# Last layer of a transformer stack: expert results scattered plainly to three planes of rows instead of accumulated into two sums

**Profile.** The page is one execution under the profiler, slowest core; times in us unless marked ns, Lnnn a source line. Parts: engine busy times, 40 slices in busy tenths (PEclk is TensorE's granted clock), DMA queues, the critical chain, the costliest instruction groups (busy, mean ns, idle before and its releaser), DMA issues. The chain is left out here.

```text
span 2082.1 us, 29433 instructions
## 1 busy us (share of the span) xinstructions
PE 1445.4 (69%) x7404; PEld 997.7 (48%) x7404; DVE 1267.7 (61%) x6154; ACT 788.5 (38%) x2507; POOL 486.7 (23%) x846
## 2 busy tenths in 40 slices
PE   4678888888888888844899559842212378455885
PEld 3355555555555555533566348732212368234563
DVE  3267777777777777756455341259879522566443
ACT  0234444444444444410222112158768311253452
POOL 6211121221222111200465200001011023100485
PEclk8689999999999999965899769965555579655897
DMA  4610000000000000042233500200000013700144
GB/s 89 148 65 2 2 2 2 2 2 2 2 2 2 2 2 2 2 125 56 36 48 47 125 0 23 69 0 1 0 0 0 1 51 100 200 1 11 32 56 63
DMA packets 64367, 71.58 MB, mean 34 GB/s; under 512 B 14173, under 2 KB 54091, under 8 KB 64037
## 3 DMA queue, kind: packets, MB, share of 16 engines
q1 hardware_dynamic: 47679, 52.11, 10.0%
q0 software_dynamic: 15424, 16.30, 5.3%
q10 hardware_dynamic: 1102, 1.35, 0.2%
HBM read 56.25 MB, written 13.48 MB: 33 GB/s over the span
## 5 line engine op out<-in xcount | busy, mean ns | idle before, releaser
L957 PE MATMUL ps<-idle 128*128 128x512 bf16 x1536 | 393.1, 383 | 1.6 <-PEq L67 1.6
L929 POOL TENSOR_TENSOR ttt_pz<-ttt_z,g_row 126x64 f32<-126x64 f32 x336 | 119.1, 354 | 630.2 <-DVE ttt_z L1117 623.3
L1012 ACT ACTIVATE ttt_junk_a<-ttt_z 126x65 f32<-126x65 f32 x336 | 87.0, 259 | 431.5 <-DVE ttt_z L1117 431.5
L997 PE MATMUL ps<-ttt_q,ttt_lhs 126*126 126x65 f32 x672 | 143.2, 295 | 103.3 <-ACT ttt_lhs L1019 80.2
L957 PEld LDWEIGHTS ps<-idle 128*128 128x128 bf16 x1536 | 155.3, 110 | 108.0 <-issue 6.8
L997 PEld LDWEIGHTS ps<-ttt_q,ttt_lhs 126*126 126x126 f32 x672 | 100.5, 188 | 183.8 <-ACT ttt_lhs L1019 183.0
L1117 DVE SCALAR_TENSOR_TENSOR ttt_z<-ps,z 126x64 f32<-126x64 f32 x336 | 97.7, 291 | 139.9 <-PE ps L999 139.9
L999 PE MATMUL ps<-ttt_zw,ttt_lhs 126*126 126x65 f32 x672 | 146.6, 300 | 0.3
L1019 ACT ACTIVATE ttt_lhs<-inner,ttt_r 126x126 f32<-126x126 f32 x320 | 128.1, 400 | 5.2 <-DVE ttt_r L1046 0.2
L2464 PE MATMUL ps<-qa_vb,qa_pt 111*111 111x16 bf16 x216 | 24.2, 243 | 147.4 <-ACT qa_pt L2534 147.4
L999 PEld LDWEIGHTS ps<-ttt_zw,ttt_lhs 126*126 126x126 f32 x672 | 100.4, 189 | 32.7 <-DVE ttt_zw L1057 0.5
(11 more groups left out here) (623 smaller groups left out, 3534.5 us busy)
## 6 DMA issues: line engine op xcount, KB each, us to landing
swiglu_w<-in_L_ffn_mlp_w_dram SPq DMA_DIRECT2D x16, 576.0 KB
w<-in_L_ffn_W_dram SPq DMA_DIRECT2D x8, 768.0 KB
swiglu_w<-in_L_ffn_mlp_w_dram SPq DMA_DIRECT2D x2, 2304.0 KB
w<-in_L_ffn_W_dram SPq DMA_DIRECT2D x8, 576.0 KB
gn_w<-in_L_ffn_fc_w_dram SPq DMA_DIRECT2D x16, 288.0 KB, 9.0
gn_w<-in_L_ffn_fc_w_dram SPq DMA_DIRECT2D x1, 4608.0 KB, 26.4
w<-in_L_ffn_W_dram SPq DMA_DIRECT2D x8, 384.0 KB
ttt_rows<-outr SPq DMA_DIRECT2D x102, 5.2 KB
```

The source lines that it names most:

```text
L929: G.tensor_tensor(pz[:, 0:HD], z, g2_row[:, :], ALU.mult).then_inc(pz_ready, 1)
L957: mm(k.ps[:, 1, :], k.idle[:, 0:128], k.idle[:, :], start=True, stop=True)
L997: mm(z_bank, lhs[:, :], q_[:, :], start=True, stop=False)
L1012: nc.scalar.activation(junk_a[:, :], zs[:, 0:HD + 1], ACT.Square, scale=HD ** -0.5, accum_out=v[:, :]).then_inc(v_ready, 1)
```

**Timings so far.**

| what | value |
|---|---|
| median of three runs | 2081.57 us (2081.52 to 2082.36) |
| the profiled execution | 2083.92 us, its span 2082.1 us |
| busy in the span | PE 69%, DVE 61%, ACT 38%, POOL 23% |
| router's DVE operations on 128x30 numbers | 0.17 to 0.24 us each, about 0.04 us between two |
| router's last DVE operation begins; first up-projection begins | 1932.10 us; 1934.24 us |
| first and last scatter begin | 1972.37 us, 2063.44 us |
| last up-projection matmul begins; last down-projection matmuls begin | 2042.88 us; 2054.74 us |
| POOL busy from 1972 to 2038 us | 54.89 of 66 us |
| reading the sums back: issues begin; each issue | 2067.00 us; 0.31 to 0.43 us (four) |
| VectorE's two additions of them | 1.36 us each, from 2073.68 and 2075.08 us |

**Task.**

```python
def _L3_ffn_ref(x, gate_w, gate_b, fc1_w, fc1_b, ln_w, ln_b, fc2_w, fc2_b):   # E = 16, FFN_H = 384, K_SHARED = 1, K_ROUTE = 3
    scores = xf @ gate_w + gate_b
    scores = scores.at[:, :K_SHARED].set(NEG_INF)
    probs = jax.nn.softmax(scores, axis=-1)
    topv, topi = jax.lax.top_k(probs, K_ROUTE)
    combine = combine.at[jnp.arange(T)[:, None], topi].add(topv)
    combine = combine.at[:, :K_SHARED].add(1.0)
    h = jnp.einsum('td,edh->eth', xf, fc1_w) + fc1_b[:, None, :]
    h = gelu(h, approximate=False)
    h = layernorm(h) * ln_w + ln_b
    y = jnp.einsum('eth,ehd->etd', h, fc2_w) + fc2_b[:, None, :]
    out = jnp.einsum('te,etd->td', combine, y)
...
h = h + _L3_ffn_ref(_layernorm(h), ...)
```

**Change tried.** Only the last layer's data change place. The router keeps apart which of a token's three choices (n) a slot holds: its matmuls go to three column ranges by n, and the target row becomes n * 666 + token; each padding slot gets a spare row of its own. The expert stage writes with a plain indirect DMA to `choices` and no longer waits for scatter m-2. All three planes are read back and added. At the start of the program one larger block of zeros is written instead of two.

```diff
 class Sparse:
+        self.choices = nc.dram_tensor(name + "_choices", [top * B * S + tiles * 128, D], F32).ap() if name == "gn" else None
 def slot_router: (kind 3; kind 0 stays)
...
+                    for n in range(K):
+                        for t in range(NT):
+                            pe.wait_ge(laned, NT * n + t + 1)
+                            ins = mm(k.ps[:, 3, n * 2 * T:(n + 1) * 2 * T], lanes[:, t, n, :], marks[:, t, n, :, :].rearrange("p w f -> p (w f)"),
+                                     start=(t == 0), stop=(t == NT - 1))
...
+                if kind == 3:
+                    step(V.tensor_scalar(spare_row[:, :], tile_n, 128.0, lane, ALU.mult, ALU.add))
+                    step(V.tensor_scalar(spare_row[:, :], spare_row[:, :], -1.0, -float(K * B * S), ALU.mult, ALU.add))
                 dve.wait_ge(mapped, 1)
-                step(V.tensor_scalar(t_plus_1[:, :], k.ps[:, 3, 0:T], 1.0, None, ALU.mult))
-                step(V.scalar_tensor_tensor(row[:, :], k.ps[:, 3, T:2 * T], float(NT), t_plus_1[:, :], ALU.mult, ALU.add))
+                    found = k.ps[:, 3, 0:K * 2 * T].rearrange("p (n w f) -> p n w f", n=K, w=2)
+                    step(V.tensor_copy(t_by_n[:, :, :], found[:, :, 0, :]))
+                    step(V.scalar_tensor_tensor(row_by_n[:, :, :], found[:, :, 1, :], float(NT), t_by_n[:, :, :], ALU.mult, ALU.add))
+                    step(V.tensor_reduce(row[:, :], row_by_n[:, :, :].rearrange("p n f -> p f n"), AX.X, ALU.add))
                 V.tensor_scalar(slots.source[:, :], row[:, :], -1.0, 0.0, ALU.add, ALU.max).then_inc(listed, 1)
                 dve.wait_ge(listed, 1)
-                step(V.tensor_scalar(empty[:, :], t_plus_1[:, :], 1.0, 1.0, ALU.min, ALU.subtract))
-                step(V.tensor_scalar(empty[:, :], empty[:, :], spare, None, ALU.mult))
-                step(V.tensor_tensor(slots.target[:, :], slots.source[:, :], empty[:, :], ALU.add))
+                    step(V.tensor_scalar(t_by_n[:, :, :], t_by_n[:, :, :], 1.0, None, ALU.min))
+                    step(V.scalar_tensor_tensor(plane[:, :], t_by_n[:, 2, :], 2.0, t_by_n[:, 1, :], ALU.mult, ALU.add))
+                    step(V.tensor_scalar(empty[:, :], row[:, :], 1.0, 1.0, ALU.min, ALU.subtract))
+                    step(V.tensor_tensor(empty[:, :], empty[:, :], spare_row[:, :], ALU.mult))
+                    step(V.scalar_tensor_tensor(plane[:, :], plane[:, :], float(B * S), empty[:, :], ALU.mult, ALU.add))
+                    step(V.tensor_tensor(slots.target[:, :], slots.source[:, :], plane[:, :], ALU.add))
 def zero_rows:
-        for rows in (k.sparse[0].sums[n], k.sparse[3].sums[n], k.choice_rows[n]):
+        for rows in (k.sparse[0].sums[n], k.choice_rows[n]):
+    sp.dma_start(k.sparse[3].choices[0:2016, :].rearrange("(s t) d -> s t d", t=21), k.zeros[0:96, :].unsqueeze(1).broadcast_to([96, 21, D])).then_inc(k.zeroed, 16)
 def norm_experts:
-        back = [k.sb("gn_back", [R, NT, D], F32, c), k.xn]
+        back = [k.sb(f"gn_back{n}", [R, NT, D], F32, c) for n in range(GN_TOPK - 1)] + [k.xn]
...
-                move_rows(sp, back[0][:, :, :], own_.sums[0][0:B * S, :].rearrange("(p t) d -> p t d", p=R), back_in)
-                move_rows(sp, back[1][:, :, :], own_.sums[1][0:B * S, :].rearrange("(p t) d -> p t d", p=R), back_in)
+                for n in range(GN_TOPK):
+                    move_rows(sp, back[n][:, :, :], own_.choices[n * B * S:(n + 1) * B * S, :].rearrange("(p t) d -> p t d", p=R), back_in)
...
-                        if m >= 2:
-                            pool.wait_ge(own_.sent[(m - 2) % 4], 16 * ((m - 2) // 4 + 1))
-                        pool.indirect_dma_start(own_.sums[m % 2], bass.IndirectOffsetOnAxis(ap=slots.target[:, m:m + 1], axis=0), y[m % 4][:, :], None,
-                                                compute_op=ALU.add).then_inc(own_.sent[m % 4], 16)
+                        pool.indirect_dma_start(own_.choices, bass.IndirectOffsetOnAxis(ap=slots.target[:, m:m + 1], axis=0), y[m % 4][:, :], None
+                                                ).then_inc(own_.sent[m % 4], 16)
...
-                dve.wait_ge(back_in, ROW_INC * 2)
-                for n in range(2):
+                dve.wait_ge(back_in, ROW_INC * GN_TOPK)
+                for n in range(GN_TOPK):
                     V.tensor_tensor(k.h[:, :, :], k.h[:, :, :], back[n][:, :, :], ALU.add).then_inc(added, 1)
```

More of the change, by code:

```diff
@@ L1400, in __init__ @@
         self.token_rows = nc.dram_tensor(name + "_token_rows", [B * S, D + EXP], F32).ap()
-        self.sums = [nc.dram_tensor(f"{name}_sums{n}", [B * S + 128, D], F32).ap() for n in range(2)]
+        self.sums = [nc.dram_tensor(f"{name}_sums{n}", [B * S + 128, D], F32).ap() for n in range(2)] if name == "swiglu" else None
+        self.choices = nc.dram_tensor(name + "_choices", [top * B * S + tiles * 128, D], F32).ap() if name == "gn" else None
         self.rows_out = k.ctx.enter_context(nc.semaphore(name + "_rows_out"))
@@ L1448, in slot_router @@
         pairs = [(t, n) for t in range(NT) for n in range(K)]
+        if kind == 3:
+            spare_row = k.sb(own_.name + "_spare_row", [128, T], F32, c)
+            t_by_n = k.sb(own_.name + "_t_by_n", [128, K, T], F32, c)
+            row_by_n = k.sb(own_.name + "_row_by_n", [128, K, T], F32, c)
+            plane = k.sb(own_.name + "_plane", [128, T], F32, c)
+            lane = k.slot_consts[:, 129 + SW_TILES:130 + SW_TILES]
         with stage(nc, "logits", "dve_done", "act_in", "act_out", "masked", "counted", "gates_ready", "laned", "mapped", "listed") as \
@@ L1473, in _ @@
                 ins.then_inc(counted, 1)
[L1475 to L1479, removed]
+                if kind == 0:
+                    for m, (t, n) in enumerate(pairs):
+                        if n == 0:
+                            pe.wait_ge(laned, t + 1)
+                        ins = mm(k.ps[:, 3, 0:2 * T], lanes[:, t, n, :], marks[:, t, n, :, :].rearrange("p w f -> p (w f)"),
+                                 start=(m == 0), stop=(m == len(pairs) - 1))
+                else:
+                    for n in range(K):
[3 more added lines that the diff above has]
+                                     start=(t == 0), stop=(t == NT - 1))
                 ins.then_inc(mapped, 1)
@@ L1575, in _ @@
                 step.wait()
-                for t in range(NT):
+                if kind == 0:
+                    for t in range(NT):
+                        for n in range(K):
+                            ins = V.tensor_scalar(lanes[:, t, n, :], lane_16[:, :], lane_of[:, t, n:n + 1], None, ALU.is_equal)
+                        ins.then_inc(laned, 1)
+                else:
                     for n in range(K):
-                        ins = V.tensor_scalar(lanes[:, t, n, :], lane_16[:, :], lane_of[:, t, n:n + 1], None, ALU.is_equal)
-                    ins.then_inc(laned, 1)
+                        for t in range(NT):
+                            V.tensor_scalar(lanes[:, t, n, :], lane_16[:, :], lane_of[:, t, n:n + 1], None, ALU.is_equal).then_inc(laned, 1)
                 step(V.tensor_tensor(past[:, :, :], upto_n[0:1, 8:8 + EXP].unsqueeze(1).broadcast_to([1, T, EXP]),
@@ L1583, in _ @@
                 step.start(V.tensor_scalar(slots.expert[:, :], past_n[:, :], float(EXP - 1), None, ALU.min))
+                if kind == 3:
+                    step(V.tensor_scalar(spare_row[:, :], tile_n, 128.0, lane, ALU.mult, ALU.add))
+                    step(V.tensor_scalar(spare_row[:, :], spare_row[:, :], -1.0, -float(K * B * S), ALU.mult, ALU.add))
                 dve.wait_ge(mapped, 1)
-                step(V.tensor_scalar(t_plus_1[:, :], k.ps[:, 3, 0:T], 1.0, None, ALU.mult))
-                step(V.scalar_tensor_tensor(row[:, :], k.ps[:, 3, T:2 * T], float(NT), t_plus_1[:, :], ALU.mult, ALU.add))
+                if kind == 0:
+                    step(V.tensor_scalar(t_plus_1[:, :], k.ps[:, 3, 0:T], 1.0, None, ALU.mult))
+                    step(V.scalar_tensor_tensor(row[:, :], k.ps[:, 3, T:2 * T], float(NT), t_plus_1[:, :], ALU.mult, ALU.add))
+                else:
+                    found = k.ps[:, 3, 0:K * 2 * T].rearrange("p (n w f) -> p n w f", n=K, w=2)
+                    step(V.tensor_copy(t_by_n[:, :, :], found[:, :, 0, :]))
+                    step(V.scalar_tensor_tensor(row_by_n[:, :, :], found[:, :, 1, :], float(NT), t_by_n[:, :, :], ALU.mult, ALU.add))
+                    step(V.tensor_reduce(row[:, :], row_by_n[:, :, :].rearrange("p n f -> p f n"), AX.X, ALU.add))
@@ L1588, in _ @@
                 V.tensor_scalar(slots.source[:, :], row[:, :], -1.0, 0.0, ALU.add, ALU.max).then_inc(listed, 1)
                 dve.wait_ge(listed, 1)
-                step(V.tensor_scalar(empty[:, :], t_plus_1[:, :], 1.0, 1.0, ALU.min, ALU.subtract))
-                step(V.tensor_scalar(empty[:, :], empty[:, :], spare, None, ALU.mult))
```

(10 more changed lines are left out.)

**Effect.** Run time went down by 0.85%.

The kernel after takes 2064.61 us (median, 2064.28 to 2065.83) beside 2081.97 us of the kernel before on the same chip: a ratio of 0.9915, 95% interval 0.9898 to 0.9932. In a second comparison it was 2064.37 us beside 2079.0 us, 0.9928 (0.9914 to 0.9941). The kernel before moves more from one execution to the next (2076.97 to 2084.61 us over all comparisons, median 2080.1 us) than the kernel after (2063.24 to 2065.88 us).

A forecast was written before the change was run, and what follows sets the result against it. The prediction took GpSimd and the scatters, then pairs of scatters waiting for each other's landing, to bound the last expert stage. Terms -5 - 7 + 1.6 + 1.5 + 1.4 = -7.5, about -9 with TensorE's better pace, gave 2072.5 us, range 2065 to 2078.

The forecast's parts named there:

- router: Last layer's router: about ten more or wider VectorE operations at some 0.2 us, of which 1.6 us delay the stage.
- read-back: End of last layer: two more issues and a third plane, about 1.5 us more on the 5.02 us landing.
- third addition: After the last layer's read-back: adding the third plane costs 1.4 us.
- expert stage: Last layer: GpSimd's pace falls to TensorE's level; 6.4 us gained by the rows, counted as 5 us.
- tail: Last layer's end: without waits between scatters, last result leaves and lands sooner, earlier results aren't held up; about 7 us gained.
- the plain scatter's price: Earlier layer, 99 rows: plain scatter held GpSimd 0.998 us against 1.613 us, so GpSimd's pace becomes 3.1 us a unit.
- The rival: Last layer: plain 128-row scatter holds GpSimd as long as an accumulating one; kernel takes 2081 us; no separate chance given.
- two equal paces disturb each other: Last expert stage: reason for counting 5 us gained instead of 6.4 us once GpSimd and TensorE are level.
- a better TensorE pace: Last layer: TensorE a little faster without accumulations in flight, taking the sum from -7.5 to about -9 us.
- the zeros lie far from any wait: Program start: the changed blocks of zeros were given no term in the sum.

**Why the gain was larger than predicted.**

**Main cause of the measured outcome.** A scatter that accumulates held GpSimd for 1.61 us, a plain one of the same 128 rows for 1.03 us, and GpSimd paced the last layer: it took 7.43 us for two units before and 6.19 us after. With the accumulation alone put back, and no waits, the last layer took 168.8 us instead of 154.5 us and the kernel 2079.3 us, about as slow as the kernel before beside it (2080.1 us). So the plain form is worth 14.2 us (168.8 - 154.5, before rounding). The change's own costs, router, read-back and third addition, are 4.2 us. The waits for earlier scatters are worth 2.2 us beside the accumulation (166.7 + 4.2 - 168.8, before rounding) and 2.5 us beside plain scatters (157.0 us with the waits alone put back). The net, -14.2 - 2.2 + 4.2 = -12.2 us, is what the last layer lost between the two traces. Each figure with something put back rests on one trace; where a kernel has two, its last layer repeats within 0.3 us.

**Of the mechanism, the expert stage was forecast rightly and the tail was not.** The prediction took the plain scatter's price from an earlier layer, 0.998 us for 99 rows, and said that GpSimd's pace would become level with TensorE's, 3.1 us a unit. It became 3.10 us, beside TensorE's 3.05 us. The rival, that a plain scatter of 128 rows would hold GpSimd as long as an accumulating one, was wrong: such a scatter measured 1.026 us. In the tail the prediction credited the gain to the dropped waits; most of it came from the shorter hold (below).

**The sizes were too small.** Forecast: 2072.5 us (2065 to 2078), that is 9 us gained; measured 2064.6 us, 17.4 us gained. Of the difference of about 8 us, 3 lie in the last layer and 5 ahead of it. Term by term:

| term, us | forecast | measured |
|---|---|---|
| expert stage, first to last up-projection | -5, and about -1.5 for a better TensorE pace | -7.8 (108.6 to 100.8) |
| tail, last up-projection to the read-back's issue | -7 | -8.6 (24.1 to 15.5) |
| router | +1.6 | +0.9 |
| read-back | +1.5 | +1.9 |
| third addition | +1.4 | +1.4 |
| last layer | -7.5, about -9 | -12.2 |
| everything ahead of the layer | 0 | -7.0 in the first two traces, about -3 between the medians of all executions |

- **Expert stage.** The prediction worked out 6.4 us from the rows and wrote down 5, "since two equal paces disturb each other", which had no row behind it. They didn't disturb each other: TensorE's four units took 12.18 us instead of 12.46 us. The last thirteen units alone went from 46.9 to 39.8 us. The 6.4 us and the 1.5 us for a better pace, 7.9 us together, would have met the measured 7.8 us.
- **Tail.** The prediction said that without the waits the last scatter would land 5.5 us after the last down-projection begins instead of 12.2 us. It landed 5.4 us after, but the waits weren't the reason, so this agreement is partly luck. With the waits gone and the accumulation kept, the scatter landed 10.1 us after: GpSimd then sent the last seven scatters one after the other, 1.86 us apart. Of the 6.8 us gained, about 2.1 us go to the waits and 4.7 us to the plain form. The terms of the 5.5 us were also off both ways: the last scatter began 3.1 us after that matmul instead of 2 us, behind others on GpSimd, and landed in 2.3 us instead of 3.5 us. The other 1.8 us of the tail lie ahead of the last down-projection, where the prediction had nothing. There the last units were held by a result buffer (four of them, `gn_y`) that became free only when scatter m-4 had landed. The chain of the kernel before shows such a hold:

```profile
2054.99 3.53 DMA gn_sums<-gn_y,gn_slot_target
2058.61 0.43 DVE gn_y L3097
```

- **Router.** The prediction counted the added operations up to the end of the router's list on VectorE, which did come 1.55 us later after the list's start. But the next stage goes by the list of rows to read, `gn_slot_source`, which the first gathers need. In all seven traces the first up-projection begins 2.85 us after that write begins, and the operations added behind it, for the rows to write, delay nothing. The write itself came 0.9 us later:

```profile
1931.39 0.18 DVE L1588 TENSOR_SCALAR gn_slot_source<-gn_row 128x30 int32<-128x30 f32 x1
...
1934.24 1.59 PE L3008 MATMUL ps<-gn_w,xt 96*111 96x384 f32 x2 [4.24 <-PEq L67]
```

In the kernel after:

```profile
1925.31 0.18 DVE L1616 TENSOR_SCALAR gn_slot_source<-gn_row 128x30 int32<-128x30 f32 x1
...
1928.16 1.59 PE L3043 MATMUL ps<-gn_w,xt 96*111 96x384 f32 x2 [5.25 <-PEq L67]
```

**The step that failed outright** is "the zeros lie far from any wait", by which the forecast put everything ahead of the last layer at nothing. Nothing waits for the zeros to land until the second half of the first layer, but their issue does hold a stage: SP needed 20.9 to 22.0 us to issue the zeros in six blocks, as before, and 18.6 to 20.1 us in five, as after, and the next stage starts 1.2 to 1.3 us after the last of them. The mean start of the first layer's loop moved by 2.4 us between the three traces with six blocks and the four with five. With six blocks put back, the kernel after took 2067.4 us (2066.0 to 2068.4), 2.9 us more than the median of its own executions (2063.2 to 2065.9); part of that may belong to the loop, which was long in that trace (777.5 us).

The program suggests a further step that no run took. With plain scatters every one of the 1,998 rows that are read back is written, since each token has its three choices; so the block of zeros for the planes isn't needed. It kept SP for 1.8 to 2.7 us.

**What stays open.** The first layer's loop took 773.5 to 778.6 us over seven traces, by how often TensorE's granted clock fell to one half for some 3 us. Kernels with five blocks of zeros had both the shortest and the longest loop, and two traces of one kernel lost time at different steps. The 3.6 us that the first pair of traces shows there are therefore not put down to the change; whether moving the loop's start shifts the odds of such drops wasn't settled. Nor are the 3 us between the loop and the last layer put down to it: over the seven traces that stretch took 1013.5 to 1018.2 us, and the kernels at both ends carry the change. The first comparison's 17.4 us is then 12.2 us of last layer, an estimated 2 to 3 us of zeros from the starts and times above, and a remainder of 2 to 3 us that the second comparison (14.6 us) doesn't have.

**What to carry to other kernels.**

Price an indirect DMA by the time that it holds GpSimd, and price the accumulating and the plain form apart: where GpSimd paces a loop, separate rows and one more addition can be cheaper than an accumulation, even with a larger read-back. An issuing engine can end a stage although nobody waits for its data, so look at its queue in every stage that the diff touches, early ones too. When two limits come out equal, take the full step to the lower pace, and look for what else was held behind the old limit. Before a gain is credited to a dropped wait, ask whether the engine would be free any earlier without it.

**What the runs showed of the hardware that was not expected.**

- An indirect scatter of 128 rows of 768 bytes from GpSimd holds it 1.61 us when it adds and 1.03 us when it writes. Its packets fall too: the software queue moved the same 16.30 MB in 12,544 packets instead of 15,424, 96 fewer for each of the 30 scatters; with the accumulation alone put back they were 15,424 again. The last landing came 2.3 us after the start of the issue instead of 3.5 us.
- One point is not shown here, since no run left the wait out on shared rows. The Trainium skill (DMA: Bandwidth & Descriptors, "Rules for kernel authors") says that an accumulating DMA reads its destination and writes it later, and that a write that lands in between is lost. By that rule the kernel before needed its wait, and separate rows are what lets it go.
- The first of SP's blocks of zeros, 672 rows, kept it for 10.9 to 12.9 us, each of the later ones of that size 1.3 to 2.8 us; one block of 2,016 rows, 1.8 to 2.7 us, was no dearer. Behind the first block, SP's time went by the number of blocks, not by their size. Why the first one takes so long wasn't tested.
